# SAGE rounds of a graph network: double-buffered rank rows, node rows loaded by ScalarE, and the two row writes of a pair set apart

### What is the reference?

```python
def _sage_conv(x, src, dst, W_l, b_l, W_r, n_nodes):
    agg = jax.ops.segment_sum(x[src], dst, num_segments=n_nodes)
    cnt = jax.ops.segment_sum(jnp.ones((src.shape[0],), x.dtype), dst, num_segments=n_nodes)
    mean = agg / jnp.maximum(cnt, 1.0)[:, None]
    out = mean @ W_l + b_l + x @ W_r
    norm = jnp.linalg.norm(out, axis=-1, keepdims=True)
    return out / jnp.maximum(norm, 1e-12)
...
    # layer 0: two convolutions, relu after each; layer 1: four, without the norm:
    def sage_conv(h, W_l, W_r, bias):
        agg = jax.ops.segment_sum(h[src], dst, num_segments=n) * inv_deg[:, None]
        return jax.nn.relu(agg @ W_l + h @ W_r + bias)
...
x = _layernorm(x + layer(x), axis=-1)      # after each of the four layers
```

### What was edited?

In the six SAGE rounds:

- The rank rows go to `ranks_in`, two buffers for each half laid over `keep`, which these rounds do not use; a unit's read waits for line 1087 of two units before.
- SyncE loads the eight window offsets of a unit in one group of register loads, where it had two groups of four. TensorE's and VectorE's offsets for the two blocks of a pair are loaded together too, and the loop bounds `lo` and `hi` likewise.
- In five of the rounds (all but the second, `norm_ln`) ScalarE issues the load of a unit's node rows `h_in`, right after it copied `h_t`; SyncE did this before.
- Block 0 of a pair is written to `rank_rows` ahead of the pair's units and block 1 behind them.
- The entries of `unit_end` move one pair later (block 1 of a pair is now written after its units). The cap of two units for a pair stays at the same entries.

```diff
+    act_loads = [r for r in sage_rounds if ROUNDS[r][1] != "norm_ln"]
...
+        ranks_in = [keep[:, s * 4 * UNIT:(s + 1) * 4 * UNIT].bitcast(F32).rearrange("p (o j f) -> p o j f", o=2, j=RPP)
+                    for s in range(2)]
...
+        def ranks_at(s, u, j):
+
+            if isinstance(u, int):
+                return ranks_in[s][:, u & 1, j, :]
+            return ranks_in[s][:, bass.ds(u & 1, 1), j, :].rearrange("p o f -> p (o f)")
+
+        def table_values(engine, t, most):
+
+            _, values = nc.values_load_multi_w_load_instructions(
+                t, engines=[engine], min_val=0, max_val=most,
+                skip_runtime_bounds_check_because="counts of distinct destinations, bounded by the number of edges")
+            return values
...
-                lo = eng.value_load(end[0:1, bass.ds(i, 1)], min_val=0, max_val=UNITS - 3)
-                hi = eng.value_load(end[0:1, bass.ds(i + 1, 1)], min_val=0, max_val=UNITS - 3)
+                _, (lo, hi) = nc.values_load_multi_w_load_instructions(end[0:1, bass.ds(i, 2)], engines=[eng.engine],
+                                                                       min_val=0, max_val=UNITS - 3)
...
                 def edge_pair(i, r=r, kind=kind):
+                    if kind == SAGE:
+                        write_row(i, 0)
                     if kind == GAT:
...
-                def write_rows(i, r=r):
-
-                    for q in range(2):
-                        start = sp.value_load(row_starts[0:1, bass.ds(block_of(i, q, r), 1)], min_val=P, max_val=P + EPAD)
-                        sp.wait_ge(y_ready[q], y_ready.at(r, i + 1))
+                def write_row(i, q, r=r):
+
+                    start, = table_values(mybir.EngineType.SP, row_starts[0:1, bass.ds(block_of(i, q, r), 1)], P + EPAD)
+                    sp.wait_ge(y_ready[q], y_ready.at(r, i + 1))
+                    sp.sem_inc(sp_turn, 1)
+                    sp.wait_ge(rows_out[1 - q], rows_out.at(r, i + q))
+                    sp.sem_inc(sp_turn, 1)
+                    sp.dma_start(rank_rows[bass.ds(start, BLOCK)].rearrange("(c p) f -> p c f", p=P),
+                                 y_rows[q][:]).then_inc(rows_out[q], 16)
+
+                def load_ranks(u, r=r):
+
+                    ends = table_values(mybir.EngineType.SP, rank_ends[0:1, bass.ds(first_window(u, 0), 2 * RPP)], EPAD)
+                    for s in range(2):
+                        sp.wait_ge(mm_ready[s], mm_ready.at(r, u - 1))
                         sp.sem_inc(sp_turn, 1)
-                        sp.wait_ge(rows_out[1 - q], rows_out.at(r, i + q))
+                        sp.wait_ge(ranks_loaded[s], ranks_loaded.at(r, u))
                         sp.sem_inc(sp_turn, 1)
-                        sp.dma_start(rank_rows[bass.ds(start, BLOCK)].rearrange("(c p) f -> p c f", p=P),
-                                     y_rows[q][:]).then_inc(rows_out[q], 16)
-
-                def load_ranks(u, s, r=r):
-                    _, ends = nc.values_load_multi_w_load_instructions(
-                        rank_ends[0:1, bass.ds(first_window(u, s), RPP)], engines=[mybir.EngineType.SP], min_val=0, max_val=EPAD)
-                    sp.wait_ge(mm_ready[s], mm_ready.at(r, u))
-                    sp.sem_inc(sp_turn, 1)
-                    for j in range(RPP):
-                        sp.dma_start(agg_in[s][:, j, :], rank_rows[bass.ds(ends[j], P)]).then_inc(ranks_loaded[s], 16)
+                        for j in range(RPP):
+                            sp.dma_start(ranks_at(s, u, j), rank_rows[bass.ds(ends[s * RPP + j], P)]).then_inc(ranks_loaded[s], 16)
...
                 def unit(u, r=r, res_of=res_of, kind=kind):
+                    if kind == SAGE:
+                        load_ranks(u)
                     for s in range(2):
                         if kind == SAGE:
-                            load_ranks(u, s)
...
-                    if not isinstance(u, int) or u + 2 <= UNITS:
+                    if r not in act_loads and (not isinstance(u, int) or u + 2 <= UNITS):
                         load_h(u + 2)
...
                 load_h(0)
-                load_h(1)
-                schedule(sp, r, edge_pair, before_units, unit, write_rows if kind == SAGE else lambda i: None)
+                if r not in act_loads:
+                    load_h(1)
+                schedule(sp, r, edge_pair, before_units, unit, (lambda i: write_row(i, 1)) if kind == SAGE else lambda i: None)
...
-                def sage_turn(i, q, r=r):
-                    _, starts = nc.values_load_multi_w_load_instructions(
-                        tile_starts[0:1, bass.ds(block_of(i, q, r) * CPB, CPB)], engines=[mybir.EngineType.PE],
-                        min_val=0, max_val=BLOCK - P)
+                def starts_of(i):
+                    low = i * (-2 * CPB) + (BLOCKS - 2) * CPB
+                    return table_values(mybir.EngineType.PE, tile_starts[0:1, bass.ds(low, 2 * CPB)], BLOCK - P)
+
+                def sage_turn(i, q, starts, r=r):
...
                 def sage_pair(i, r=r):
+                    more = not (isinstance(i, int) and i == PAIRS - 1)
+                    if more:
+                        starts = starts_of(i + 1)
                     for q in range(2):
                         pe.wait_ge(run_ready[q], run_ready.at(r, i + 1))
                         pe.wait_ge(y_ready[q], y_ready.at(r, i))
@@ -959,9 +985,9 @@
                             last = pe.matmul(pe_bank[2 + q][:, k * P:(k + 1) * P], mean_t[q][:, k * P:(k + 1) * P],
                                              w_l[r][:], start=True, stop=True, skip_group_check=True)
                         last.then_inc(yp_ready[q], 1)
-                    if not (isinstance(i, int) and i == PAIRS - 1):
+                    if more:
                         for q in range(2):
-                            sage_turn(i + 1, q)
+                            sage_turn(i + 1, q, starts)
...
-                            last = pe.matmul(o_bank[s][:, j * P:(j + 1) * P], hot_node[s][:, j, :], agg_in[s][:, j, :],
+                            last = pe.matmul(o_bank[s][:, j * P:(j + 1) * P], hot_node[s][:, j, :], ranks_at(s, u, j),
...
-                def turned(u, s, r=r):
+                def turned(u, s, r=r, h_of=h_of):
                     act.wait_ge(htp_ready[s], htp_ready.at(r, u + 1))
                     act.wait_ge(self_ready[s], self_ready.at(r, u))
                     act.activation(wide(h_t[s]), ht_bank[s][:], ACT.Copy).then_inc(ht_ready[s], 1)
+                    if r in act_loads and (not isinstance(u, int) or u + 1 <= UNITS):
+                        act.dma_start(flat(h_in[s]), group_dram(h_of, u + 1, s, r)).then_inc(h_loaded[s], 16)
...
-                end = unit_end[t][0:1, 1:PAIRS + 1]
                 first_keys = pe_bank[1][0:1, 0:BLOCKS].rearrange("o (i q) -> o i q", q=2)
-                done(dve.tensor_copy(end, first_keys[:, :, 0] if t else first_keys[:, ::-1, 1]))
+                if t == 0:
+                    end = unit_end[t][0:1, 2:PAIRS + 1]
+                    done(dve.tensor_copy(end, first_keys[:, ::-1, 1][:, 0:PAIRS - 1]))
+                else:
+                    end = unit_end[t][0:1, 1:PAIRS + 1]
+                    done(dve.tensor_copy(end, first_keys[:, :, 0]))
                 done(dve.tensor_scalar(end, end, SHIFT, None, ALU.logical_shift_right))
                 if t == 0:
 
                     done(dve.tensor_scalar(end, end, -1.0, float(UNITS - 1), ALU.mult, ALU.add))
                     done(dve.tensor_scalar(end, end, 0.0, None, ALU.max))
-                    done(dve.tensor_tensor(end, end, most_units[:], ALU.min))
+                    done(dve.tensor_tensor(end, end, most_units[:, 1:PAIRS], ALU.min))
...
-                def means(i, q, r=r):
-
-                    b = block_of(i, q, r)
-                    at = dve.value_load(last_ranks[0:1, bass.ds(b, 1)], min_val=0, max_val=BLOCK - 1)
+                def last_ranks_of(i):
+                    return table_values(mybir.EngineType.DVE, last_ranks[0:1, bass.ds(i * -2 + (BLOCKS - 2), 2)], BLOCK - 1)
+
+                def means(i, q, lasts, r=r):
+
+                    b, at = block_of(i, q, r), lasts[1 - q]
```

More of the change, by code:

```diff
@@ L949, in sage_turn @@
                     for k in range(CPB):
-                        last = pe.matmul(pe_bank[q][:, bass.ds(starts[k], P)], gath[q][:, k, :], hot_rank[q][:, k, :],
+                        last = pe.matmul(pe_bank[q][:, bass.ds(starts[(1 - q) * CPB + k], P)], gath[q][:, k, :], hot_rank[q][:, k, :],
                                          start=False, stop=k == CPB - 1, skip_group_check=True)
@@ L1119, in _ @@
                         own_rows(0, s)
+                    starts = starts_of(0)
                     for q in range(2):
-                        sage_turn(0, q)
+                        sage_turn(0, q, starts)
                 else:
@@ L1182, in _ @@
             for r in range(NR):
-                kind, tail, _, _, h_to, _, _, _ = ROUNDS[r]
```

(7 more changed lines are left out.)

### Where does the old version spend its time?

The page is one execution under the profiler, slowest core; times in us unless marked ns, Lnnn a source line. Parts: engine busy times, 40 slices in busy tenths (PEclk is TensorE's granted clock), DMA queues, the critical chain, the costliest instruction groups (busy, mean ns, idle before and its releaser), DMA issues. The chain is left out here.

```text
span 16928.5 us, 286915 instructions
## 1 busy us (share of the span) xinstructions
PE 10451.3 (62%) x51672; PEld 7575.9 (45%) x51673; DVE 8224.3 (49%) x25011; ACT 4579.1 (27%) x9542; POOL 5251.0 (31%) x6075
## 2 busy tenths in 40 slices
PE   3766566666666666666666666555444446777765
PEld 1122355555555555555555555453333333444444
DVE  5776444456653222222222233336888884444457
ACT  0000111234442111111111122223555542222237
POOL 0545322222222222222222222223333335555520
PEclk9887777777777777787777777776666667888776
DMA  9100244444444444444444444444333333333358
GB/s 337 38 3 1 84 129 132 131 141 150 149 144 134 132 137 128 134 135 135 131 131 137 131 142 146 146 147 136 120 120 120 120 116 99 97 97 95 96 154 270
DMA packets 2090718, 2169.80 MB, mean 128 GB/s; under 512 B 312033, under 2 KB 1419234, under 8 KB 2077614
## 3 DMA queue, kind: packets, MB, share of 16 engines
q1 hardware_dynamic: 1482726, 1280.06, 25.1%
q10 hardware_dynamic: 444844, 617.62, 10.1%
q0 software_dynamic: 163072, 271.31, 5.9%
HBM read 1407.48 MB, written 826.93 MB: 132 GB/s over the span
## 5 line engine op out<-in xcount | busy, mean ns | idle before, releaser
L1087 PE MATMUL o_bank<-agg_in,gsrc_t 128*128 128x128 f32 x9408 | 1765.6, 347 | 2179.4 <-DMA agg_in<-rank_rows 1939.5
L1806 DVE TENSOR_TENSOR gsrc_t<-node_no,keep 128x512 f32<-128x512 f32 x1176 | 813.7, 692 | 4454.8 <-PE o_bank L1087 3900.5
L1087 PEld LDWEIGHTS o_bank<-agg_in,gsrc_t 128*128 128x128 f32 x9408 | 1567.4, 252 | 2385.1 <-issue 1338.1
L756 POOL DMA_INDIRECT gath<-node_a,g_idx x1176 | 1128.2, 959 | 3862.6 <-PE edge_bank L950 3155.1
L1075 PE MATMUL o_bank<-w_r,h_t 128*128 128x128 f32 x9408 | 1931.7, 369 | 0.0
L1075 PEld LDWEIGHTS o_bank<-w_r,h_t 128*128 128x128 f32 x9408 | 1649.2, 264 | 393.4 <-issue 393.4
L756 POOL DMA_INDIRECT gath<-node_x,g_idx x784 | 781.8, 997 | 1985.5 <-PE edge_bank L950 920.9
L1261 ACT ACTIVATE h_t<-ht_bank 128x512 f32<-128x512 f32 x1176 | 683.9, 594 | 2415.9 <-PE ht_bank L1065 1488.9
L765 POOL DMA_INDIRECT agg<-y_rows,s_idx x784 | 885.8, 1130 | 1441.2 <-DVE s_idx L1775 1080.6
L756 POOL DMA_INDIRECT gath<-node_b,g_idx x784 | 797.6, 1017 | 1484.3 <-PE edge_bank L950 927.3
L1065 PE MATMUL ht_bank<-ident,h_in 128*128 128x128 f32 x4704 | 912.4, 329 | 395.8 <-issue 338.0
(11 more groups left out here) (388 smaller groups left out, 19022.1 us busy)
## 6 DMA issues: line engine op xcount, KB each, us to landing
agg_in<-rank_rows SPq DMA_DIRECT2D x4704, 64.0 KB
node_a<-h_out ACTq DMA_DIRECT2D x784, 256.0 KB
h_in<-node_a SPq DMA_DIRECT2D x784, 256.0 KB
rank_rows<-y_rows SPq DMA_DIRECT2D x588, 256.0 KB
node_x<-h_out ACTq DMA_DIRECT2D x394, 256.0 KB
node_b<-h_out ACTq DMA_DIRECT2D x394, 256.0 KB
agg<-zeros ACTq DMA_DIRECT2D x98, 1024.0 KB
h_in<-node_x SPq DMA_DIRECT2D x392, 256.0 KB
```

The costliest lines, as they stand in the source:

```text
L756: pool.indirect_dma_start(gath[q][:, k, :], None, h_of, bass.IndirectOffsetOnAxis(g_idx[q][:, k:k + 1], 0)).then_inc(gathered[q], 16)
L1087: last = pe.matmul(o_bank[s][:, j * P:(j + 1) * P], hot_node[s][:, j, :], agg_in[s][:, j, :], start=False, stop=j == RPP - 1, skip_group_c ...
L1806: dve.tensor_tensor(hot_node[s], node_no[:].unsqueeze(1).to_broadcast([P, RPP, P]), of.unsqueeze(2).to_broadcast([P, RPP, P]), ALU.is_equa ...
```

### How fast was the old version?

| | |
|---|---|
| median of 3 runs | 16937.52 us (16930.59 to 16992.88) |
| the profiled execution | 16930.28 us, span 16928.5 us |
| TensorE busy, granted clock | 62% of the span, 0.749 of full speed |
| VectorE, ScalarE, GpSimd busy | 49%, 27%, 31% |
| DMA | 128 GB/s mean; the hardware queue q1 takes 25.1% of 16 engines' span |
| 5400 to 6800 us, a round with relu alone: TensorE busy, clock | 925.05 of 1400 us, 0.75 |

### What happened to the run time?

The edit saved 4.4% of the run time.

The changed kernel took 16194.86 us (median of 8 runs, 16166.33 to 16218.79), the kernel before beside it 16938.79 us: a ratio of 0.9555, 95% interval 0.9543 to 0.9567, or 744 us less. That lies inside the predicted range, but not by the terms that the prediction added up, as the rest shows.

The account below looks back on a forecast made before the run. SyncE, limited mostly by its own instructions, was taken to hold up TensorE's rank rows. 3.3 us of rank wait plus 0.7 us, times 294 pairs, is 1,180 us, discounted to about 950: 15,990 us, range 15,500 to 16,600.

Parts of the forecast that it names:

- The sum behind it: About 3.3 us a pair of rank wait plus 0.7 us: 4.0 us, times 294 pairs 1,180 us, discounted to about 950 us.
- one that did not come: TensorE's wait for rank rows ahead of line 1087: about 3.3 us a pair was to go.
- The engine that sets the pace: SyncE behind TensorE's rank wait: limited mostly by its own instructions, its listed waits only about 4 us a pair.
- the grouping of TensorE's loads and the clock together: On TensorE: merged offset loads and less time at the lower clock, 0.7 us a pair together.
- two groups made one: SyncE's offset loads: one of two groups per unit goes, estimated at 0.5 to 1 us each.
- The waits that running ahead should hide: SyncE one unit ahead hides rank waits of a pair's second unit and the first's second half; rank-wait total 3.3 us a pair.
- The 3.33 us that the prediction read: TensorE's rank wait in the second half of a pair's first unit, cited as one that running ahead should hide.
- The first half of the first unit: TensorE's rank wait there, 2.78 us, expected to stay: its reads still follow block 0's write, which waits for ScalarE's copy.
- the way to the other side: Early write ties SyncE to TensorE's current pair, prefetch breaks each pair: 1 us a pair net loss, 17,230 us; slower 0.07.
- all 2.3 us a pair: Node loads taken off SyncE, 2.3 us a pair of its issuing.
- longer tails: VectorE and ScalarE in the three rounds with a norm: a little less gain, the discount from 1,180 to about 950 us.

### Why was the prediction right, and where its sum was wrong?

The prediction said 15,990 us, 15,500 to 16,600; measured were 16,195 us, 744 us or 4.45% less than before. Direction and rough size were right. The sum behind it was not: a term that it left out, about 4 us a pair, stood in for one that did not come, so that the time fell into the range is luck. A pair here is two blocks of edges with the two units of nodes behind them; 294 pairs are touched. SyncE reads a unit's rank rows back in two halves.

**The main cause.** The gain came from the runtime bounds tests that the new load helper leaves out. The kernel before with these tests removed and nothing else changed took 16,212 us against 17,378 us, 0.933, while the whole change, on a chip with nearly the same time before, took 16,423 us against 17,361 us, 0.946. With the tests put back into the changed kernel it took 17,639 us, 1.5% slower than the kernel before. So the tests account for more than all of the gain, and the other parts together lost about 210 us. A test is a register operation of 147 ns and an assertion of 18 ns (medians of SyncE's rows in the kernel before) for each value loaded.

**The engine that sets the pace.** The prediction read that SyncE, mostly limited by its own instructions and not by the waits listed for it, stands behind TensorE's wait for rank rows. The runs bear this out for about two thirds of the effect of the tests: with the tests off on SyncE alone the kernel took 0.959 of the time before (2.4 us a pair less), off on TensorE alone 0.979 (1.2 us). What was missed is the second path. TensorE's sequencer spent 2.1 us a pair more before than after on register work in its own way (idle time without a releaser ahead of its transposes and its clearing matmul, 5400 to 6800 us of both traces). With the tests off on TensorE alone 1.9 us of this went, before any grouping. The prediction gave 0.7 us a pair to the grouping of TensorE's loads and the clock together.

**The size of the test.** The prediction saw the offset loads only as two groups made one, 0.5 to 1 us a unit. The diff showed the argument that drops the test, and the trace of the kernel before had the rows: 165 ns for each value, 16 window offsets and 2 row starts a pair on SyncE (3.0 us), 8 tile starts on TensorE (1.3 us), 2 last ranks on VectorE. This is the step that failed: the term was not in the sum at all, and it was worth 1,166 us (4.0 us a pair) by itself.

**The waits that running ahead should hide.** The prediction took 3.3 us a pair off the rank wait: the waits of a pair's second unit and of the second half of its first. TensorE's idle time ahead of the rank matmuls fell by only 0.6 us a pair (8.1 to 7.5) from 5400 to 6800 us, and its wait for rank rows over the launch rose from 1,940 to 2,110 us. The 3.33 us that the prediction read were of one pair. On average before, the first unit's second half waited 2.3 us and the second unit 0.8 us, while the first half waited 5.0 us. After, they were 0.3, 1.5 and 6.0 us: what the second half gained, the other two took back for the most part. The second half's gain needs no second buffer: in the kernel before with the tests off and one buffer it waits 0.7 us. And when SyncE's reads in the changed kernel wait for the unit before, as with one buffer, the kernel takes 16,460 us, 0.2% more, which is within the noise.

**The first half of the first unit, and the way to the other side.** The prediction expected the wait of that half to stay, and it grew from 5.0 to 6.0 us on average. It named what could go wrong: a write ahead of the units ties SyncE to TensorE's current pair. It gave this 1 us a pair net, in a case that it held unlikely (0.07). It did happen, in 50 of some 52 pairs of the stretch, and the gain of the tests covered it. SyncE waited 6.3 us in each for ScalarE's copy of the rows. With both writes behind the units again the kernel took 15,739 us, 684 us or 2.3 us a pair less than the changed kernel. That is also 473 us less than the kernel before with the tests off, so the other parts do gain once the early write is gone.

**ScalarE's node loads.** The prediction counted all 2.3 us a pair as SyncE's gain; giving them back to SyncE cost 191 us, 0.8 us in each of the 245 pairs of the five rounds that the change touches with them. SyncE's 6.3 us of waiting for the copy can hide the rest; that this is the reason was not tested.

**The rounds with a norm.** The prediction took off some 230 us for longer tails in these three. Nearly all of the gain was missing there: the three rounds gained 80, -103 and 77 us, the three with relu alone 221, 221 and 228. The `norm_ln` round took 1,753 us before; it took 1,859 us when the changed kernel was run again and 1,692 us with both writes behind the units. So the early write costs it more than its whole loss.

**The clock.** TensorE's busy time fell by 2.0 us a pair, with a mean granted clock of 0.83 in place of 0.75 from 5400 to 6800 us (the engine was at 2.4 GHz for two thirds of that time in place of half of it, at 1.2 GHz for the rest), while its idle share fell from 34% to 30%. The prediction had this only as a part of its 0.7 us. That the shorter pauses cause the higher clock was not tested separately.

**What stays open.** Parts that were taken back one at a time leave a remainder. The 210 us that the rest of the change cost are +684 for the early write, -191 for the node loads, -37 for the run-ahead, and some -250 us that falls to the merged loads, to the table of units moved by one pair, and to interactions, which no run isolates. What running ahead is worth once both writes stand behind the units was not tried.

### What carries over to other kernels?

When a diff replaces a register load, look for what else the load does: bounds tests of some 0.17 us a value were worth 4.0 us a pair here, on sequencers that set the pace. A prefetch gains little behind a blocking instruction in the same queue, so an issue that waits for the current step's result belongs behind the reads that could run ahead; moving one such write back gained 684 us. A wait read off one pair may not be typical: take the mean over a stretch before putting it into a sum. And when a change has several parts, time the smallest one alone; here it gave more than the whole.

### What did the hardware show beyond that?

Many of SyncE's instructions take longer while GpSimd issues gathers. In the kernel before, from 5400 to 6800 us, SyncE's register moves have a mean of 144 ns there (253 of them) and 30 ns outside (757); of its assertions, usually 18 ns long, 44 of 315 took over 500 ns there and 1 of 570 outside, up to 713 ns. Two rank reads in a row were issued 0.81 us apart on average there (152 cases) and 0.51 us outside (369 cases); in the changed kernel 0.74 and 0.59 us. (Gathers less than 1.5 us apart count as one stretch of gathers, reads less than 1.5 us apart as in a row.) What the two engines share was not tried, so a cause is not shown.

The same pair of kernels differed between two timings: the kernel before took 16,939 and 17,361 us, the changed one 16,195 and 16,423 us, so that the ratio moved from 0.9555 to 0.9458. On the three chips of the experiments the kernel before took 16,958, 17,361 and 17,378 us.
